# Routed feed-forward of a macaron block: two passes of four groups per phase, 128-row cells two to a tile, and one order of steps for tiles and shared expert

### What does this kernel compute?

```
def ffn(x):                                   # x: 4096 x 128
    xn = layernorm(x) * ln_scale + ln_bias
    probs = softmax(xn @ gate_w.T)            # 8 experts
    p, idx = top_k(probs, 2);  p = p / (sum(p) + 1e-5)
    w = each token's p at its two experts, 0 elsewhere
    out = swiglu(x, sWg, sWu, sWd)            # shared expert, inner width 256
    for e in range(8):
        out = out + w[:, e:e+1] * swiglu(x, Wg[e], Wu[e], Wd[e])
    return out
x = x + 0.5 * ffn(layernorm(x))
x = x + attention(layernorm(x), keys, values) # relu projections, softmax, + its own input
x = x + 0.5 * ffn(layernorm(x))
```

### What was edited?

- A phase is two passes of four groups. Each pass has its own slots in device memory, its own counts and its own table, and scatters, tile loads and results of the two passes have semaphores of their own.
- A unit of slots is a cell of 128 rows of one expert (before: a tile of 256 rows of one expert). Two cells make a tile, so a tile holds two experts' weights, each copied apart: gate and up weights into two buffers, down weights into two (before: three buffers of all). A pass has 20 tiles, so a phase has 40 (before 39). A tile takes two loads, two table reads per copied part, and products of 128 columns where they had 256.
- Tiles and halves of the shared expert are steps of one list, `steps`. The second pass's scatters and table, the read-back and the adding of the first pass's results, and the preparation of the first attention group stand beside the tiles of the list.
- After phase 0, groups 4 to 7 are added to x by GpSimd while attention runs on the groups before them (`CP`). After phase 1, groups 0 to 3 are added and stored beside the tiles of the second pass.

More of the change, by code:

```diff
@@ L33 @@
 ROW, ROW_ID, ROW_W = 144, 128, 129
-TILE = 256
-BLK = TILE // P
-NT = (2 * NTOK + NE * (TILE - 1)) // TILE
-CAP = NTOK + TILE
-SLOTS = NE * CAP + TILE
-NOWHERE = 1 << 20
[L40 to L43, removed]
+CELL = 128
[7 more added lines that the diff above has]
+REGION = NE * CAP + CELL
+NOWHERE = 1 << 20
+BATCHES = ((0, (0, 1)), (0, (2, 3)), (1, (4, 5)), (1, (6, 7)),
+           (2, (0, 1)), (2, (2, 3)), (3, (4,)), (3, (5, 6)), (3, (7,)))
+FIRST_OF = tuple(next(n for n, (q, _) in enumerate(BATCHES) if q == p) for p in range(PASSES)) + (len(BATCHES),)
+FIRST_BATCHES = FIRST_OF[2]
+BT = 2 * GT
 NTT = NG * GT
@@ L113, in build @@
         t_le = sb("t_le", [1, NE, NE])
-        t_ge, t_gx = sb("t_ge", [1, NT, NE]), sb("t_gx", [1, NT, NE])
-        t_et, t_st, t_dt, t_ec, t_row = (sb(f"t_{n}", [1, NT]) for n in ("et", "st", "dt", "ec", "row"))
-        table = sb("table", [1, 3, NT], U32)
+        t_ge, t_gx = sb("t_ge", [1, NC, NE]), sb("t_gx", [1, NC, NE])
+        t_et, t_st, t_dt, t_ec, t_row = (sb(f"t_{n}", [1, NC]) for n in ("et", "st", "dt", "ec", "row"))
+        table = sb("table", [1, 2, 3, NC], U32)
         k_stack = sb("k_stack", [P, HI, KEYS], F32R)
@@ L215, in tiles_of, with phase_of @@
         def tiles_of(n):
-            ph, groups = BATCHES[n]
+            groups = BATCHES[n][1]
             return slice(groups[0] * GT, (groups[-1] + 1) * GT)
+        def phase_of(n):
+            return BATCHES[n][0] // 2
         def tiles_before(n):
@@ L296, in build @@
         late = []
-        for n in range(PER_PHASE, len(BATCHES) - 1):
+        for n in range(FIRST_BATCHES, len(BATCHES) - 1):
             groups = BATCHES[n][1]
@@ L313, in build @@
             k = fill(behind_m, 4 * (k + 2), route_of(n, R1)) // 4
+            if n + 1 == FIRST_OF[3]:
+                at_end[k].append(("CNT", 2))
+                fill(behind_m, 4 * (k + 1), tabulate_of(2, TB))
             for ev in scatters(n):
@@ L346, in step_events @@
             return out + at_end[k]
-        attention = [("CB", 0)] + [("MOM", 0, t) for t in range(GT)] + [("LN", 0), ("Z", 0), ("YT", 0), ("PROJ", 0), ("PROJ", 1)]
-        attention += [("CB", g) for g in range(1, NG)]
+        attention = []
         attention += maxima(0) + maxima(1) + maxima(2) + maxima(3) + [("MT", 0), ("PROJ", 2)] + maxima(4) + maxima(5)
@@ L385, in build @@
[L385 to L401, removed]
+        step_of = {e[1]: n for n, e in enumerate(e for e in events if e[0] == "GU")}
@@ new lines, in build @@
+        down_of = {e[1]: n for n, e in enumerate(e for e in events if e[0] == "DN")}
+        step_at, down_at = list(step_of), list(down_of)
+        assert len(step_at) == 2 * STEPS and len(down_at) == 2 * (NG + 2 * NT)
+        in_step = [e for ev in first[first.index(("POS", 0)) + 1:first.index(("GU", ("T", 0)))]
+                   for e in ([("KEY", i) for i in range(HI)] if ev == ("KEYS",) else [ev] if ev[0] in ("LG", "POS", "CNT", "GU") else [])]
+        paced = dict(zip((e for e in first[:first.index(("GU", ("T", 0)))] if e[0] == "SC" and e[2]), in_step))
@@ new lines, in build, with downs_before, added_before @@
+        paced.update(zip(scatters(m)[1:4], [("GU", ("H", 1, k)) for k in (1, 2, 3)]))
+        paced.update(zip(scatters(m)[5:], [("GU", ("H", 1, 8)), ("GU", ("H", 1, 9)), ("LG", n, NG - 1)]))
+        def downs_before(what):
+            k = step_of[what] - 2
+            if k < 0:
+                return 0
+            last = step_at[k]
+            if last[0] == "H" and last[2] % 2 == 0:
+                last = step_at[k + 1]
+            return down_of[last] + 1
+        def added_before(n):
+            shared = sum(what[0] == "H" for what in down_at[:n])
+            return shared, n - shared
@@ L444, in ffn @@
                 for e in range(NE):
[L445 to L461, removed]
@@ L465, in load_results, with results_landed @@
+            def results_landed(q):
+                for G in range((q + 1) * NT - YRING, (q + 1) * NT):
+                    sp.wait_ge(slot_out[G % YRING], landed(G))
             def load_results(g):
@@ L489, in place, with store @@
                                  d["recip"][:, j, :].unsqueeze(1).broadcast_to([HI, DH, GTOK])).then_inc(rden_placed, 16)
[L491 to L499, removed]
+            def store(g):
                 sp.wait_ge(combined, NG + g + 1)
@@ L536, in logits @@
             def logits(n, g):
-                ph, groups = BATCHES[n]
+                ph = phase_of(n)
                 pe.wait_ge(s_freed, use_of["ZT", ph, g] + 1)
@@ new lines, in turn_slots, with down_projection @@
+            def turn_slots(G):
+                pe.wait_ge(slot_in[G % ZRING], (G // ZRING + 1) * BLK * 16)
+                b = claim(use_of["TU", G])
+                for c in range(BLK):
+                    last = turn(psum[:, b, c * P:(c + 1) * P], slots_of(G)[:, c, 0:H])
+                last.then_inc(s_filled, 1)
+            def down_projection(what):
+                k, n = step_of[what], down_of[what]
+                pe.wait_ge(h_ready, k + 1)
+                if n >= 2:
+                    shared, scaled = added_before(n - 1)
+                    if down_at[n - 2][0] == "H":
+                        pe.wait_ge(shared_added, shared)
+                    else:
+                        pe.wait_ge(y_scaled, scaled)
+                if n == NG + 2 * NT + 1:
+                    pe.wait_ge(acc_copied, 2 * NG)
+                if what[0] == "H":
+                    for t in range(GT):
+                        for i in range(2):
+                            last = mm(psum[:, Y_BANK[n % 2], t * H:(t + 1) * H], h[:, (k - 1 + i) % 2, t * P:(t + 1) * P],
+                                      w[:, 0, 2 * INTER + i * H:2 * INTER + (i + 1) * H], start=i == 0, stop=i == 1)
+                else:
+                    G = what[1]
+                    pe.wait_ge(down_copied, (G + 1) * BLK)
@@ L661, in ffn @@
-                down(NT - 1)
+                            last = mm(psum[:, Y_BANK[n % 2], b * H:(b + 1) * H], h[:, k % 2, (i * BLK + b) * CELL:(i * BLK + b + 1) * CELL],
+                                      w_down[:, G % 2, b, i * H:(i + 1) * H], start=i == 0, stop=i == 1)
+                last.then_inc(down_done, 1)
             def run(order):
@@ L670, in run @@
                             pe.wait_ge(s_freed, use_of["MT", u] + 1)
+                        if k == 0 and jp == 0:
+                            pe.wait_ge(h_ready, STEPS)
                         b = claim(use_of[ev])
@@ L727, in run @@
                         project_keys()
-            def run_stage(ph, order):
-                for ev in order:
-                    if ev[0] == "GU":
-                        gate_up(ph, ev[1])
-                    elif ev[0] == "DS":
-                        down_shared(ph, ev[1])
-                    else:
-                        run([ev])
-            run_stage(0, first)
-            ffn(0)
+                    elif kind == "GU":
+                        gate_up(ev[1])
+                    elif kind == "TU":
+                        turn_slots(ev[1])
+                    elif kind == "DN":
+                        down_projection(ev[1])
+            run(first)
             pe.wait_ge(v_padded, HI)
-            pe.wait_ge(wq_split, 1)
             pe.wait_ge(k_step, 3)
-            pe.wait_ge(ident_rounded, 1)
             run(attention)
-            run_stage(1, second)
-            ffn(1)
+            run(second)
         @block.scalar
@@ L831, in run @@
                             act.wait_ge(av_done, k - PRING + 1)
+                        if k == 2 and jp == 0:
+                            for G in range(2 * NT - YRING, 2 * NT):
+                                act.wait_ge(slot_out[G % YRING], landed(G))
                         nc.scalar.activation(probs[:, k % PRING, 2 * jp:2 * jp + 2, :], psum[:, b:b + 2, :], ACT.Exp,
@@ L864, in run @@
                         _, ph, g = ev
-                        if ph and g == NG - 1:
+                        if ph and g > 4:
                             act.wait_ge(av_done, NK)
@@ L885, in run @@
                         keys_and_values()
+                    elif kind == "KV":
                         pad_values()
-            def run_stage(ph, order):
-                for ev in order:
-                    if ev[0] == "GU":
-                        gate(ph, ev[1])
-                    else:
-                        run([ev])
-            run_stage(0, first)
-            ffn(0)
+                    elif kind == "GU":
+                        gate(ev[1])
+                    elif kind == "TU":
+                        G = ev[1]
+                        if G >= 2:
+                            act.wait_ge(up_ready, step_of["T", G - 2] + 1)
+                        nc.scalar.copy(zslot_T[:, G % 2, :], psum[:, b, 0:BLK * CELL]).then_inc(s_freed, 1)
+                    elif kind == "DN" and ev[1][0] == "T":
+                        scale_y(ev[1])
```

(76 more changed lines are left out.)

377 lines of the change are left out of this document (155 added, 222 removed).

### What did one profiled run look like?

The page is one execution under the profiler, slowest core; times in us unless marked ns, Lnnn a source line. Parts: engine busy times, 40 slices in busy tenths (PEclk is TensorE's granted clock), DMA queues, the critical chain, the costliest instruction groups (busy, mean ns, idle before and its releaser), DMA issues.

```text
span 925.2 us, 13954 instructions
## 1 busy us (share of the span) xinstructions
PE 726.7 (79%) x4418; PEld 431.7 (47%) x4418; DVE 561.2 (61%) x1162; ACT 524.9 (57%) x877; POOL 465.9 (50%) x600
## 2 busy tenths in 40 slices
PE   2546979999805888888888788887886888999970
PEld 2422548999702333333333333333332545999960
DVE  6353334444354789898989689884992454444424
ACT  3433214555401588888888878886877431555540
POOL 8446744667752232424242623667437371566770
PEclk9999999999955599999999999997999789999995
DMA  7312122333160000000000000010011031233319
GB/s 236 113 36 90 58 64 82 97 95 95 47 182 0 1 8 7 20 7 20 7 19 6 17 8 17 30 36 24 27 33 53 15 109 49 84 92 93 93 43 272
DMA packets 69519, 55.13 MB, mean 60 GB/s; under 512 B 12828, under 2 KB 62751, under 8 KB 69446
## 3 DMA queue, kind: packets, MB, share of 16 engines
q1 hardware_dynamic: 60358, 36.38, 14.0%
q0 software_dynamic: 9088, 17.86, 5.3%
HBM read 29.14 MB, written 24.53 MB: 58 GB/s over the span
## 4 chain that ended last, share of the span: by engine, by line
PE 60%; DVE 14%; ACT 10%; POOL 6%; issue 6%; DMA 2%; SPq 1%; POOLq 0%; DVEq 0%; ACTq 0%
PE psum L714 10%; DVE neg_max L1158 9%; PE psum L649 8%; PE psum L674 8%; PE psum L620 7%; PE psum L625 7%; ACT probs L832 6%; PE psum L685 4%; PE psum L596 3%; PE psum L511 3%; PE psum L593 3%; PE psum L606 3%; PE psum L541 2%; POOL slot_rows L1251 2%; ACT zrow L757 2%
## 5 line engine op out<-in xcount | busy, mean ns | idle before, releaser
L1158 DVE TENSOR_REDUCE neg_max<-psum 128x1 f32<-128x512 f32 x512 | 333.4, 684 | 73.8 <-PE psum L685 67.3
L832 ACT ACTIVATE probs<-psum 128x1024 f32<-128x1024 f32 x256 | 255.3, 1025 | 67.6 <-PE psum L674 61.7
L1114 DVE TENSOR_TENSOR work<-work,psum 128x512 f32<-128x512 f32 x110 | 74.4, 687 | 145.0 <-PE psum L625 90.9
L685 PE MATMUL psum<-k_stack,q_parts 32*128 32x512 f32 x512 | 134.1, 518 | 34.3 <-DVE neg_max L1158 32.7
L1251 POOL DMA_INDIRECT slot_rows<-zrow,slot x128 | 128.6, 1004 | 59.9 <-issue 30.7
L674 PE MATMUL psum<-q_full,k_stack 32*128 32x512 f32 x512 | 125.9, 496 | 26.8 <-ACT probs L832 20.7
L714 PE MATMUL psum<-probs,v_pad 128*32 128x512 f32 x1024 | 141.3, 625 | 0.3
L674 PEld LDWEIGHTS psum<-q_full,k_stack 32*128 32x128 f32 x512 | 49.0, 188 | 164.0 <-ACT probs L832 103.1
L1258 POOL DMA_INDIRECT result_rows<-yrow,zslot x80 | 82.0, 1025 | 69.0 <-ACT yrow L808 39.5
L793 ACT ACTIVATE work<-psum 128x512 f32<-128x512 f32 x110 | 65.6, 597 | 81.3 <-PE psum L593 55.0
L1321 POOL TENSOR_TENSOR q_parts<-q_first,q_round 128x512 fp32r<-128x512 f32 x32 | 40.7, 1271 | 129.3 <-ACT q_first L840 129.3
(11 more groups left out here) (183 smaller groups left out, 940.0 us busy)
## 6 DMA issues: line engine op xcount, KB each, us to landing
zrow<-result_rows SPq DMA_DIRECT2D x32, 256.0 KB, 4.8
zslot<-slot_rows SPq DMA_DIRECT2D x40, 144.0 KB, 2.2
probs<-slot_rows SPq DMA_DIRECT2D x38, 144.0 KB, 2.2
slot_rows<-padrow SPq DMA_DIRECT2D x17, 144.0 KB, 1.9
x<-in_x SPq DMA_DIRECT2D x8, 256.0 KB, 4.0
slot_rows<-zrow,slot POOLq DMA_INDIRECT x128, 2.3
acc<-acc SPq DMA_DIRECT2D x64, 32.0 KB
acc<-recip SPq DMA_DIRECT2D x32, 64.0 KB
```

Of the source, the lines that this page charges most:

```text
L685: mm(bank(M_BANK[m % 3]), q_parts[rows, u % 2, qt * P:(qt + 1) * P], k_stack[rows, u % HI, :], start=True, stop=True).then_inc(m_filled, 1)
L832: nc.scalar.activation(probs[:, k % PRING, 2 * jp:2 * jp + 2, :], psum[:, b:b + 2, :], ACT.Exp, scale=float(DH) ** -0.5).then_inc(s_freed, 1)
L1114: tt(h[:, k % 2, :], silu[:, k % 2, :], bank(U_BANK[k % 2]), ALU.mult).then_inc(h_ready, 1)
L1158: reduce(neg_max[:, u % 2, qt, j:j + 1], bank(M_BANK[m % 3]), AX.X, ALU.max, negate=True).then_inc(m_freed, 1)
```

### What were the times without the change?

| | before |
|---|---|
| median of three runs | 927.49 us |
| the profiled execution, its span | 927.03 us, 925.2 us |
| TensorE (PE) busy | 726.7 us (79%) |
| VectorE (DVE) busy | 561.2 us (61%) |
| ScalarE (ACT) busy | 524.9 us (57%) |
| GpSimd (POOL) busy | 465.9 us (50%) |
| chain that ended last, by engine | PE 60%, DVE 14%, ACT 10%, POOL 6%, issue 6%, DMA 2% |

### Did it help?

The kernel now needs 1.1% more time.

The changed kernel takes 938.74 us (median of ten runs, 931.61 to 940.7), the kernel before 926.82 us beside it: a ratio of 1.0114, 95% interval 1.0086 to 1.0142. The profiled execution took 938.32 us, its span is 936.5 us.

The account below looks back on a forecast made before the run. The prediction took TensorE to bound the kernel while tiles run, with the gain in its waits at stage borders: 31 + 12 + 5 + 10 + 10 = 68 us off, 8 + 6 + 3 = 17 on, 51 less: 876 us (850 to 900).

Parts of the forecast that it names:

- 31 us between phase 0's last product and attention: Border from phase 0 to attention: of 33 us landing, reading back, adding and preparing group 0, 31 us move beside tiles.
- 10 at the end: End of kernel: 31 us after the last down product, 21 of them reads and stores; half move beside tiles, 10 us off.
- 5 ahead of the first shared product: Start of kernel: key work and the table leave the path ahead of the first shared step, 5 us off.
- the sentence that charged 0.1 us per tile: Tile loop: 128-column products, copies split in four and more table reads cost 0.1 us per tile, 8 us over 80 tiles.
- The rival named for this: Tile loop: VectorE's copies and four reads hold TensorE to 3.65 us a tile, 70 us, near 938 us; slower given 0.06.
- products of 128 columns cost little: TensorE's tile products: 128 columns cost little more than 256, 1.06 against 1.03 us per tile.
- 167 less 12: Phase 0, first shared step to last product: 167 us, tiles and shared groups fill 152; 12 us of waits come off.
- the 14 us for copies and added tiles: Tile stages of both phases: 8 us for 128-column products, split copies and reads, plus 6 us for two more tiles.
- 172 less 10: Phase 1's tile stretch: a chain of late batches similar to phase 0's waits, 10 us off.
- waits on the last scatters, the loads and phase 1's late batches: Tile stretches: 12 us off in phase 0 for last scatters and loads, 10 us off in phase 1 for late batches.

### Why was the prediction wrong?

The forecast was 876 us (850 to 900), 51 us less; measured were 938.74 us, 12 us more. Of the 63 us between forecast and result, mending the order of SyncE's queue took back 12 us, leaving out two register reads per tile another 26 us, and 25 us stay open.

- **The borders gave what was forecast or more.** Expected were 31 us between phase 0's last product and attention, 10 at the end and 5 ahead of the first shared product; the traces show 31.7, 9.6 and 10.6 us. That part of the mechanism was right. (The 31 us that the forecast counted at the end are 28.9 us from the end of the last down product; from its start they are 31.)
- **The main cause of the outcome: a tile was charged 0.1 us and cost 0.37 us.** The step that failed is the sentence that charged 0.1 us per tile, 8 us in all, for products of 128 columns, split copies and more table reads. It took VectorE for an engine with idle time, since its copy waited for TensorE. But VectorE works off product, read, copy, read, copy, read, copy, read, copy in its own order. A read takes 0.30 us and starts beside the copy ahead of it, 0.19 us of address arithmetic and smaller steps follow, and only then can the next copy start: the copies start 0.76 to 0.79 us apart though they last 0.29 to 0.43 us. So VectorE's loop took 3.2 to 3.3 us and set the tile, 3.21 us against 2.84 us before. Keeping the expert's number in the register from the gate and up copies to the down copies, two reads fewer per tile, took the kernel from 927.1 to 901.0 us with the second cost below removed. With no reads at all it was 903.2 us there (each copy then takes a fixed expert, so the results are those of other experts), no faster, so two reads per tile already hide behind TensorE.
- **The rival named for this was the right mechanism, with too high a price.** It had VectorE's copies and reads at 3.65 us per tile, 70 us in all, and the kernel at 938 us. That total came out by luck: 3.21 us per tile is 30 us over 80 tiles (0.37 each), and the rest came from the next point and from gains that did not come (the last point).
- **The second cost was not in the sum: SyncE's queue at the border between passes.** Eight pads (transfers that fill free slots and must land before the second pass loads) of 1.1 us each were issued behind a tile load that waited for a free buffer, and eight read-backs of 0.6 to 1.4 us each were issued ahead of tile loads that TensorE needed next; it stood idle for up to 9.3 us, and its clock was granted at 0.89 of full on average in the 60 us around. Moving the pads ahead of four tile loads and putting a tile load between read-backs, and nothing else, took the kernel from 938.7 to 927.1 us (12 us by the medians, 8 us by the ratios to the kernel before), with the clock at 1.00 in those 60 us.
- **Together they turn the verdict.** Without register reads alone the kernel took 923.0 us, with SyncE's new order alone 927.1 us, with both 903.2 us: 35.5 us less than the change as made, and 2.5% faster than the kernel before. The whole computation, with SyncE's new order and two reads per tile left, took 901.0 us, 2.6% faster (ratio 0.974, 0.969 to 0.979). Each cost hides part of the other: without reads alone phase 0 took 197.7 us up to attention where it had 196.9 us, since TensorE waited 6.5 us more for slot loads and normalised rows, and with the border mended alone VectorE still set the pace (TensorE's waits for VectorE's product in phase 0 were 5.7 us, 4.1 us before that edit).
- **That products of 128 columns cost little was right.** With reads and border out of the way a tile's chain is TensorE alone, eight products of 128 columns in 0.89 us where four of 256 took 0.86 to 0.87 us, and the tile takes 2.90 us: 0.06 us more than before.
- **What stays open: about 25 us between 901 us and the forecast.** With both costs removed, phase 0 from its first shared product to its last down product took 178.5 us where the forecast's terms make 162 (167 less 12, and half of the 14 us for copies and added tiles), and phase 1 took 181.5 us where they make 169 (172 less 10, and the other half). These terms took 22 us off for waits on the last scatters, the loads and phase 1's late batches. That gain did not come: TensorE stood idle in the two stretches for 6.6 and 8.8 us before, and for 10.8 and 13.0 us with both costs removed. The waits there are for slot loads (7.5 us in phase 0, 4.3 us in phase 1), for GpSimd's normalised rows (2.6 us) and, in phase 1, for VectorE's ranking of the late batch (4.0 us, 3.7 us before), with the clock at 0.83 to 0.93 in five windows of 25 us. Scattering three token tiles earlier moved the waits and left the time at 900.0 us. Which of these is worth how much was not settled.

The Trainium skill, "DMA: Bandwidth & Descriptors", section "Latency and other measured facts", puts the floor of a `tensor_load` at about 600 ns. The trace has the register reads under that name, and here they took less: 0.30 us in the median of 320, 0.297 us at the least. The measurement decides. By the page's figure four reads would take an estimated 2.4 us of a tile of 2.84 us, so it too would have called for adding up VectorE's loop.

### What carries over to other kernels?

Here a register read from on-chip memory held up the next instruction of an in-order engine as a piece of work does, though the page of the profile counts it as idle time put down to "issue" (73.6 us ahead of the down copies, 51.5 of them "issue"). Before adding reads to a loop, add up the engine's whole order, waits and reads included, against the loop's time, and read a value once and keep it. When work is cut into passes to overlap their ends, look at each queue's order at the new border: what the next pass needs (the pads) must not stand behind a wait that has nothing to do with it, and transfers that can wait (the read-backs) must not stand ahead of the loads that the next step waits for. A gain at a border that was sized correctly can still be spent in the steady loop; size the loop from the engine that gets the new instructions, not only from the one that bounds it now.

### What was not expected of the hardware?

- Issuing is not free: a pad with its address from the table held SyncE 1.1 us, of which the transfer's own instruction was 0.33 us and the register read 0.28 us (medians of 32), and the issue of a read-back of 256 KB held it 0.6 to 1.4 us at the border.
- A register read runs beside the copy ahead of it, but the next copy waits for it: the copies started 0.76 to 0.79 us apart whether they lasted 0.43 or 0.29 us.
- Two costs on different engines added up to more than their parts: 15.7 and 11.6 us alone, 35.5 us together.
